# Softmax reciprocals spread by DMA, and attention keys turned by VectorE blocks and DMAs

**Profile.** How to read it: one execution, slowest core, us unless ns; L and a number is a source line. 1 busy time by engine, 2 the same in 40 slices (tenths; PEclk the granted TensorE clock), 3 DMA queues, 4 the chain that set the end, 5 groups by cost and what they waited for, 6 DMA issues and landing times. The chain is left out here.

```text
span 1764.4 us, 27805 instructions
## 1 busy us (share of the span) xinstructions
PE 1577.8 (89%) x9749; PEld 965.2 (55%) x9880; DVE 1102.9 (63%) x2061; ACT 1038.9 (59%) x1874; POOL 1103.4 (63%) x782
## 2 busy tenths in 40 slices
PE   2788999999999999689889999999976899999668
PEld 0366666666666654344555555555533877764323
DVE  7446666666666675582577777777744575657463
ACT  1338877777778775331365666666641486768241
POOL 6527868677686776443577877678643376657261
PEclk9898999999999999899999999999998999999879
DMA  3214555464554546500245543444441166547500
GB/s 119 113 61 104 129 106 141 89 152 127 106 140 90 115 109 130 185 22 13 95 115 134 136 130 79 133 132 96 102 90 60 46 145 143 115 84 148 170 41 24
DMA packets 245611, 188.32 MB, mean 107 GB/s; under 512 B 23729, under 2 KB 237105, under 8 KB 238305
## 3 DMA queue, kind: packets, MB, share of 16 engines
q1 hardware_dynamic: 241104, 148.27, 36.1%
q10 hardware_dynamic: 4368, 38.28, 5.9%
HBM read 76.35 MB, written 1.05 MB: 44 GB/s over the span
## 5 line engine op out<-in xcount | busy, mean ns | idle before, releaser
L926 POOL TENSOR_TENSOR l1x_probs<-l1x_exp,l1x_probs 128x768 bf16<-128x768 f32 x128 | 233.0, 1829 | 89.2 <-ACT l1x_probs L685 89.1
L926 POOL TENSOR_TENSOR l2x_probs<-l2x_exp,l2x_probs 128x512 bf16<-128x512 f32 x128 | 163.6, 1282 | 68.9 <-ACT l2x_probs L685 68.7
L677 ACT ACTIVATE l1x_exp<-psum,l1x_exp_bias,l1x_q_scale 128x768 f32<-128x768 f32 x128 | 126.6, 989 | 112.9 <-DVE l1x_exp_bias L856 112.5
L31 PE MATMUL psum<-round_weights_hi,context_T_hi 128*128 128x256 bf16 (+1 forms) x640 | 173.9, 272 | 9.7 <-PEq L1467 6.1
L677 ACT ACTIVATE l2x_exp<-l2x_exp,l2x_exp_bias 128x512 f32<-128x512 f32 x128 | 92.3, 721 | 150.4 <-DVE l2x_exp_bias L850 149.7
L854 DVE TENSOR_REDUCE l1x_score_max<-psum 128x1 f32<-128x768 f32 x128 | 121.9, 953 | 92.2 <-PE psum L33 92.1
L33 PE MATMUL psum<-round_weights_hi,context_T_lo 128*128 128x256 bf16 (+1 forms) x640 | 173.8, 272 | 0.0
L32 PE MATMUL psum<-round_weights_lo,context_T_hi 128*128 128x256 bf16 (+1 forms) x640 | 173.8, 272 | 0.0
L936 POOL TENSOR_TENSOR round_weights_lo<-round_weights,round_weights_hi 128x1024 bf16<-128x1024 f32 (+1 forms) x60 | 124.3, 2075 | 66.0 <-ACT round_weights_hi L710 65.9
L926 POOL TENSOR_TENSOR l3x_probs<-l3x_exp,l3x_probs 128x768 bf16<-128x768 f32 x64 | 116.4, 1823 | 48.5 <-ACT l3x_probs L685 48.4
L873 DVE STREAM_TRANSPOSE l1x_prob_blocks<-l1x_probs 128x768 f32<-128x768 f32 x128 | 124.2, 970 | 28.6 <-POOL l1x_probs L926 28.4
(11 more groups left out here) (379 smaller groups left out, 4747.9 us busy)
## 6 DMA issues: line engine op xcount, KB each, us to landing
l1x_pT<-l1x_prob_blocks SPq DMA_DIRECT2D x512, 96.0 KB, 2.3
l2x_pT<-l2x_prob_blocks SPq DMA_DIRECT2D x512, 64.0 KB, 2.0
l3x_pT<-l3x_prob_blocks SPq DMA_DIRECT2D x256, 96.0 KB, 2.3
round_weights<-l_qkv_dram ACTq DMA_DIRECT2D x12, 1536.0 KB, 6.0
l1x_wo_raw<-l_wo_dram ACTq DMA_DIRECT2D x7, 1024.0 KB, 8.2
l2x_wo_raw<-l_wo_dram ACTq DMA_DIRECT2D x7, 1024.0 KB, 8.3
round_weights<-l_qkv_dram SPq DMA_DIRECT2D x4, 1536.0 KB, 10.4
l3f_w_raw<-l_w_dram SPq DMA_DIRECT2D x6, 1024.0 KB, 12.8
```

What stands on the lines that cost most here:

```text
L31: pe.matmul(out, lh, rh, start=first, stop=False)
L677: act.activation(E[:], E[:] if self.rope else c.ps[:, lo:hi], ACT.Exp, bias=self.bias[:, i:i + 1], scale=scale, accum_out=self.sums[:, i:i ...
L926: pool.tensor_tensor(low, self.E[u % 3][:], high, ALU.subtract).then_inc(self.p_lo, 1)
```

**Starting point.**

| what | value |
|---|---|
| profiled execution / its span | 1766.18 us / 1764.4 us |
| TensorE busy | 1577.8 us (89%) |
| VectorE, ScalarE, GpSimd busy | 1102.9 (63%), 1038.9 (59%), 1103.4 (63%) us |
| mean granted TensorE clock | 0.964 |
| idle of TensorE before the reciprocal transposes (L545), ended by VectorE's output (L882) | 10.6 us in 13 waits |
| GpSimd: low part of one unit's probabilities, first attention (L926) | 1829 ns x128 |
| GpSimd: low part of a third of the projection weights, first attention (L936) | 2138 ns |
| share of 16 DMA engines' span, main queue | 36.1% |

**Task.**

```python
# first (l1x): 32 query heads, 8 key heads, head size 128, keys = context + latents (768), RMS norm of q and k
# second (l2x): the same heads, keys = context alone (512), rotary positions, mask added
# third (l3x): 16 query heads, 4 key heads, head size 96, keys = context + latents (768), no norm
q, k, v = h @ Wq, kv @ Wk, kv @ Wv
p = softmax(q @ k.T * HD ** -0.5)          # per query head
x = x + tanh(gate) * ((p @ v) @ Wo)
```

**Patch.** Reciprocals: SyncE writes the four columns of a group's reciprocals to a row in device memory, and a second DMA reads that row into all partitions; VectorE's scaling of the output reads this tile. The four TensorE transposes and ScalarE's copy are gone, in all three attentions. Keys of the first and third attention: the projected (and in the first, scaled) keys are split into 16-bit high and low halves of one word, VectorE transposes the words in 32 x 32 blocks, and four DMAs per half put the blocks into place; the scores read the halves of these words. The TensorE transposes of keys, and the two PSUM splits behind them, are gone there. In the first attention the low half is a new GpSimd pass of 128 x 768, and ScalarE has a new copy of 128 x 768. The query weights' features and the order of the probabilities' blocks are permuted to match. The second attention turns keys as before. Load semaphores of the feed-forward parts are shared between layers.

```diff
@@ Core
+        self.recip_rows = nc.dram_tensor("recip_rows", (4, GROUP * P), F32, kind="Internal").ap()
@@ Attention.__init__
-        self.turn_slots = (9, 10, 13) if rope else (9, 13)
-        self.turn_bank = 3 if rope else 5
+        self.turn_slots = (9, 10, 13) if rope else ()
+        self.key_block_slot = 10 if norm else 7
+        self.turn_bank = 3
@@ TensorE
-        if u % 8 == 0:
-            self.wait(pe, self.turn_lo, self.XN * H + 2)
-        elif u % 4 == 0:
-            self.wait(pe, self.turn_lo, self.XN * (H + 1))
+        if u % 8 == 0 and not self.rope:
+            self.wait(pe, self.k_turned, 64 * (H + 1))
+            self.wait(pe, self.job_dve, self.NBLK * (H + 1))
+        elif u % 4 == 0 and self.rope:
+            self.wait(pe, self.turn_lo, 3 * H + t + 2)
...
-            last = three(pe, c.ps[:, lo + at:lo + end], q, [w[0:HD, at:end] for w in self.kT[H % 2]], True, True)
+            last = three(pe, c.ps[:, lo + at:lo + end], q, [w[0:HD, at:end] for w in self.key_columns(H)], True, True)
...
-            self.wait(pe, self.recip_saved, q + 1)
+            self.wait(pe, self.o_made, q)
...
-    def pe_recip(self, pe, q):
-
-        self.wait(pe, self.recip_done, q + 1)
-        self.wait(pe, self.o_made, q)
-        for h in range(GROUP):
-            i = (4 * q + h) % self.UNITS
-            last = pe.transpose(self.c.bank(4, P, self.HD, at=h * P),
-                                self.recip[:, i:i + 1].to_broadcast([P, self.HD]), self.c.ident[:])
-        last.then_inc(self.recip_made, 1)
@@ ScalarE, first attention, slot 8
-            last = act.activation(self.key_rows[0][:, i, :], self.k_raw[:, i, :], ACT.Copy, scale=self.k_scale[:, i:i + 1])
+            last = act.activation(self.key_rows[:, i, :], self.k_raw[:, i, :], ACT.Copy, scale=self.k_scale[:, i:i + 1])
         last.then_inc(self.k_rows, 1)
+        self.wait(act, self.k_rows, H + 1)
+        self.wait(act, self.k_blocks, H)
+        act.activation(self.key_parts(H)[0], self.key_rows.rearrange("p i n -> p (i n)"), ACT.Copy).then_inc(self.k_hi, 1)
...
-    def act_recip(self, act, q):
-
-        self.wait(act, self.recip_made, q + 1)
-        act.activation(self.recip_sb[0:self.HD, :], self.c.bank(4, BANK, self.HD), ACT.Copy)\
-           .then_inc(self.recip_saved, 1)
@@ VectorE
+    def dve_key_blocks(self, dve, H):
+
+        if self.norm:
+            self.wait(dve, self.k_lo, H + 1)
+        else:
+            self.wait(dve, self.job_dve, self.NBLK * H + self.KVB)
+        self.wait(dve, self.k_turned, 64 * H)
+        dve.transpose(out=self.key_blocks[:].rearrange("p j i b -> p i j b"),
+                      in_=self.key_words[H % len(self.key_words)][:].rearrange("p i (j b) -> p i j b", b=32))\
+           .then_inc(self.k_blocks, 1)
...
+        self.wait(dve, self.recip_spread[q % 2], 16 * (q // 2 + 1))
         self.wait(dve, self.o_lo, q)
         dve.tensor_tensor(out, made, scale, ALU.mult).then_inc(self.o_made, 1)
@@ GpSimd, first attention, slot 9
+    def pool_key_low(self, pool, H):
+        self.wait(pool, self.k_hi, H + 1)
+        high, low = self.key_parts(H)
+        pool.tensor_tensor(low, self.key_rows.rearrange("p i n -> p (i n)"), high, ALU.subtract).then_inc(self.k_lo, 1)
@@ SyncE
+        order = "p (k j) h b -> p j k (h b)" if self.rope else "p (j k) h b -> p j k (h b)"
...
+    def sp_keys(self, sp, H):
+
+        n = 32 * self.KB
+        self.wait(sp, self.k_blocks, H + 1)
+        self.wait(sp, self.scored, 8 * (H - 1))
+        for i in range(4):
+            src = self.key_blocks[32 * i:32 * i + 32].rearrange("a j k b -> a j (k b)")
+            sp.dma_start(self.kT[H % 2][0:self.HD, i * n:(i + 1) * n], src).then_inc(self.k_turned, 16)
+
+    def sp_recip_row(self, sp, q):
+
+        cols = slice(4 * q % self.UNITS, 4 * q % self.UNITS + 4)
+        self.wait(sp, self.recip_done, q + 1)
+        self.wait(sp, self.o_made, q - 3)
+        sp.dma_start(self.c.recip_rows[q % 4].rearrange("(h n) -> n h", h=GROUP), self.recip[:, cols],
+                     allow_slow_non_contiguous=True).then_inc(self.recip_row, 16)
+
+    def sp_recip_spread(self, sp, q):
+
+        self.wait(sp, self.recip_row, 16 * (q + 1))
+        self.wait(sp, self.o_made, q - 1)
+        sp.dma_start(self.spread[q % 2][0:self.HD, :], self.c.recip_rows[q % 4].partition_broadcast(self.HD))\
+          .then_inc(self.recip_spread[q % 2], 16)
 
     def sync(self, sp, loads):
...
-        for q in range(self.Q):
-            self.sp_quad(sp, q)
+        for s in range(-self.LEAD, self.END):
+            if not self.rope:
+                for H in self.half_at(s, self.key_block_slot + 1):
+                    self.sp_keys(sp, H)
+            for q in self.quad_at(s, 6):
+                self.sp_quad(sp, q)
+            for q in self.quad_at(s, 10):
+                self.sp_recip_spread(sp, q)
+            for q in self.quad_at(s, 6):
+                self.sp_recip_row(sp, q)
```

More of the change, by code:

```diff
@@ L54, in __init__ @@
         self.chain_done = self.sem("chain_done")
-        self.attention_sems = {}
+        self.attention_sems, self.piece_loads = {}, []
+        self.recip_rows = nc.dram_tensor("recip_rows", (4, GROUP * P), F32, kind="Internal").ap()
         self.ps = ctx.enter_context(nc.psum_tensor("psum", [P, 8 * BANK], F32))
@@ L372, in __init__ @@
             "k_sq": H * norm, "k_sum": H * norm, "k_steps": 2 * H * norm, "k_rows": (norm + 2 * rope) * H,
-            "q_steps": 2 * H * norm, "q_rows": 2 * H * rope, "q_scaled": H * norm, "q_summed": H * norm,
+            "q_steps": 2 * H * norm, "q_rows": 2 * H * rope, "q_scaled": H * norm, "q_summed": H * norm, "q_sums_made": H * norm,
+            "k_hi": H * norm, "k_lo": H * norm, "k_blocks": H * (not rope), "k_turned": 64 * H * (not rope),
             "turn_made": self.XN * H, "turn_hi": self.XN * H, "turn_lo": self.XN * H,
             "scored": U, "max_done": U * (norm or rope), "bias_done": U, "exp_done": U, "recip_done": Q,
-            "recip_made": Q, "recip_saved": Q, "p_hi": U, "p_lo": U, "p_blocks": U,
+            "recip_row": 16 * Q, "recip_spread0": 8 * Q, "recip_spread1": 8 * Q, "p_hi": U, "p_lo": U, "p_blocks": U,
             "p_turned0": 256 * len(range(0, Q, 3)), "p_turned1": 256 * len(range(1, Q, 3)),
@@ L393, in __init__ @@
         self.turn_made, self.turn_hi, self.turn_lo = s["turn_made"], s["turn_hi"], s["turn_lo"]
+        self.q_sums_made, self.k_hi, self.k_lo = s["q_sums_made"], s["k_hi"], s["k_lo"]
+        self.k_blocks, self.k_turned = s["k_blocks"], s["k_turned"]
         self.scored, self.max_done, self.bias_done, self.exp_done = (
             s["scored"], s["max_done"], s["bias_done"], s["exp_done"])
-        self.recip_done, self.recip_made, self.recip_saved = s["recip_done"], s["recip_made"], s["recip_saved"]
+        self.recip_done, self.recip_row = s["recip_done"], s["recip_row"]
+        self.recip_spread = [s["recip_spread0"], s["recip_spread1"]]
         self.p_hi, self.p_lo, self.p_blocks = s["p_hi"], s["p_lo"], s["p_blocks"]
@@ L434, in pieces_at @@
         return [p for p in range(first, first + self.job_pieces[r]) if p < 4 * self.NBLK * self.H]
-    def turns_by(self, s):
-        return sum(1 for off in self.turn_slots for h in range(self.H) if 8 * h - self.LEAD + off <= s)
     def word_parts(self, v):
@@ L479, in pe_piece @@
             last.then_inc(self.job_made, 1)
[L481 to L490, removed]
-            self.wait(pe, self.q_rows, 2 * H + k)
-            for h in range(GROUP):
[L493 to L506, removed]
-        last.then_inc(self.turn_made, 1)
@@ new lines, in pe_turn @@
+    def pe_turn(self, pe, H, k):
+        c = self.c
+        self.wait(pe, self.turn_lo, 3 * H + k)
+        if k == 0:
+            self.wait(pe, self.k_rows, 2 * H + 2)
+            rows = self.key_rows[H % 2][:].rearrange("p i n -> p (i n)")
+        else:
+            self.wait(pe, self.q_rows, 2 * H + k)
+            rows = self.query_rows[k - 1][:]
+        for i in range(4):
+            last = pe.transpose(c.bank(3, P, at=i * P), rows[:, i * P:(i + 1) * P], c.ident[:])
+        last.then_inc(self.turn_made, 1)
@@ new lines, in pe_query_sums, with key_columns @@
+    def pe_query_sums(self, pe, H, s):
+        c = self.c
+        self.wait(pe, self.q_steps, 2 * H + 2)
+        self.wait(pe, self.x_done, (s - self.PV - 4) // 4)
+        for i in range(2 * GROUP):
+            for part in range(2):
+                last = pe.matmul(c.bank(5, 1, at=i), self.q_sq_parts[part][:, i * P:(i + 1) * P],
+                                 c.ones16[:, 0:1], start=part == 0, stop=part == 1)
+        last.then_inc(self.q_sums_made, 1)
+    def key_columns(self, H):
+        return self.kT[H % 2] if self.rope else self.word_parts(self.kT[H % 2][:])
@@ L553, in pe_output @@
             self.wait(pe, self.x_done, q)
-            if not self.rope:
-                self.wait(pe, self.turn_lo, self.turns_by(s))
             if self.norm:
```

(104 more changed lines are left out.)

**Forecast.** TensorE was taken to bound the steady first and third attention. Savings of 35 (reciprocals), 16 (keys) and 10 us (waits), less 10 for interleaved halves, gave 51 at most; less 11, 1731 us, 8 times in 10 between 1714 and 1754.

**Outcome.** The edit cost 5.5% of the run time.

The changed kernel takes 1868.77 us (median of four runs, 1860.33 to 1876.55) against 1771.62 us before: ratio 1.0549, interval 1.0502 to 1.0596. It is slower by 97 us where 40 us of gain were forecast. The profiled execution took 1873.78 us, its span is 1871.9 us.

The account below looks back on a forecast made before the run.

Parts of the forecast that it names:

- 35 us off TensorE for the reciprocals' transposes: All three attentions: four transposes per group leave TensorE, 80 groups at 0.44 us each, 35 us saved.
- 16 us for the keys': First and third attention: six key transposes per half leave TensorE, 0.66 us each over 16 + 8 halves, 16 us.
- The forecast's strongest way to a loss: GpSimd's bunched work and 4-byte reciprocal writes delay VectorE or SyncE 2.5 us in 24 halves: 1778 us; slower 0.08.
- the doubt: First attention: GpSimd's 1.83 us pass per half sits beside a 2.14 us weight split, and VectorE waits in order.
- 10 us for the interleaved halves: Products on turned keys come every 0.228 us, not 0.215: about 0.05 us per unit, 10 us over 192 units.

**Why the prediction was wrong.**

**The step that failed.** The forecast took 35 us off TensorE for the reciprocals' transposes and 16 us for the keys', because TensorE was busy 98% of the steady stretches and what it saves there should reach the end. The two DMAs that replace the reciprocals' transposes were left out of that sum: off TensorE, they seemed to cost nothing. That is the step that failed. With the reciprocals put back on TensorE and only the keys changed, the kernel took 1778.21 us against 1769 us before, so of the 97 us lost the reciprocals lost about 88. (With the other order of issue they cost 56 us on their own and 57 us beside the new keys, so the two parts add up.)

**The main cause: the reciprocal row goes out in 4-byte pieces on the queue that carries the probabilities, and is read back one group too late on the same queue.** Writing it in 16-byte pieces alone brought the kernel from 1869 to 1812 us (one run). Issuing the row ahead of its group's sixteen transfers and the read-back right after them, alone, brought it to 1835 us. Both together brought it to 1771 us, the time before. So the two make up the loss, and the pieces are the larger part: at either setting of the other, the pieces are worth 57 to 64 us and the order 34 to 41 us.

**How the pieces cost.** Against the kernel in which only the keys changed (38.0% of 1779.5 us), the packets on the main DMA queue took 80 us more in the kernel with 16-byte pieces (41.8% of 1810.2) and 190 us more in the change as given (46.3% of 1871.9); divided by 80 groups that is 1.0 and 2.4 us of all sixteen DMA engines for one group's reciprocals, row and read-back. With 4-byte pieces ahead of the sixteen transfers (59.8% of 1829.8) it is 5.2 us, and VectorE waits 59 us for probabilities that the transfers have not moved yet. In the change as given it was the key transfers of the first attention that the pieces held up: ScalarE waited 30.4 us for them, and 5.5 us with 16-byte pieces. What happens to a 4-byte piece within an engine, the traces do not show. The Trainium skill, page "DMA: Bandwidth & Descriptors", section "Specifications", gives 512 bytes as the least transfer for full rate and says that shorter ones are read, changed and written back. Both sizes lie under that; that the same bytes took 57 us less in a quarter of the pieces fits a cost by the piece, and the read-back of a piece itself is shown by no run here.

**How the order cost.** SyncE's issues are not free: the sixteen transfers of a group took 10.2 to 15.1 us to issue in the second attention, where a group had lasted 13.5 us. The read-back of a group's row stood behind the next group's sixteen, and behind SyncE's wait for the blocks that they move. VectorE waited for it 74 us between 940 and 1380 us, and as VectorE's list is in order its maxima and low parts came late, then TensorE (387 of 440 us busy, against 383 of 390 before). In the same share of the attention TensorE had 114 matmuls fewer, but its busy time did not fall: behind the waits its mean granted clock went from 1.00 to 0.95, a mix of its levels of 2.4 and 1.2 GHz. At 0.44 us for four transposes those matmuls were worth 13 us, so by estimate some 17 us of the loss there came by the clock. The forecast's strongest way to a loss named the 4-byte writes but not the late read-back, and gave it 2.5 us in each half of the first and third attention. The loss was largest in the second (431 to 486 us), which it left out, as that attention only loses work on TensorE.

**The keys: right in the doubt, wrong in the sum.** The forecast said that a new GpSimd pass of 1.83 us would stand in a crowded slot and VectorE would wait for it. With only the keys changed it did, 18.8 us in the first attention, and with VectorE making that half itself the kernel went from 1778 to 1769 us. But even then keys turned outside TensorE gain nothing, where 16 us of transposes less 10 us for the interleaved halves had been counted as gain.

**The gain itself was sized too high.** With both repairs, the second attention gains 9 us of 14 us. The first is as long as before (551 us): between 200 and 670 us TensorE there is busy 446 of 470 us and waits 17 us for VectorE's low values, which wait for ScalarE and GpSimd (before, 2.1 us between 200 and 680 us). None of the other engines was full there (GpSimd, the busiest, 80%); what shows in place of TensorE's work is its waits for them, and theirs for one another. The stretches behind the attentions are 9 us longer. The repairs also leave VectorE a strided read, 0.38 us more per group. And the repaired kernel still has GpSimd's pass over the keys, which cost 9 us where only the keys were changed; both repairs with VectorE making that half were not run together. Which of these takes how much of the missing 40 us is open.

**What to carry to other kernels.**

Work that is moved off a full engine onto a DMA queue has to be priced on that queue: how long the transfers ahead of it take to issue, how many pieces it has, and what waits in order for the one that lands last. When a small transfer feeds an engine that everything else depends on, issue it before the bulk of the next step, and lay its destination out so that each partition writes one piece. Price a saving on a 98% busy engine only up to the point where the next engine's waits begin, and look at what the change adds behind the end of the loop, too.

**What was not expected of the hardware.**

The same 2 KB row per group, in 512 pieces rather than 128, was worth 57 us over 80 groups, 0.7 us per group on the whole kernel's time. Putting 4-byte pieces ahead of bulk transfers on the same queue raised the queue's busy share from 46.3% to 59.8% with the same packets and bytes (307152 packets, 177.02 MB in both); with 16-byte pieces the order made no such difference (41.8% and 42.4%). And the mean granted clock of TensorE in the second attention's stretch was 0.95 where it waited for VectorE (88% busy), against 1.00 when it was 98% busy.
